# Gated steps per batch instead of per feature half, attention scores of four heads from unstacked q and k, and no transfers inside the kernel

**Profiler page.** The page is one execution under the profiler, slowest core; times in us unless marked ns, Lnnn a source line. Parts: engine busy times, 40 slices in busy tenths (PEclk is TensorE's granted clock), DMA queues, the critical chain, the costliest instruction groups (busy, mean ns, idle before and its releaser), DMA issues.

```text
span 251.2 us, 3194 instructions; the slowest of 8 cores (246.8 to 251.2 us)
## 1 busy us (share of the span) xinstructions
PE 186.1 (74%) x1106; PEld 154.6 (62%) x1106; DVE 135.9 (54%) x341; ACT 112.5 (45%) x271; POOL 53.4 (21%) x54
## 2 busy tenths in 40 slices
PE   6796199999999999979259986501969951996540
PEld 6595178878878887869258864301959831683440
DVE  2471444475577387968136589220765850792445
ACT  4452143734554272445137863020774980693110
POOL 1000006590370056570000754200000000030102
PEclk9799569999999999999959999965797995799655
DMA  6978600000000000007910002597380297002212
GB/s 156 243 169 193 204 0 0 0 3 1 1 0 3 0 0 0 3 0 104 127 19 3 0 3 49 98 132 98 68 100 3 47 130 102 17 8 31 81 50 83
DMA packets 11984, 14.63 MB, mean 58 GB/s; under 512 B 960, under 2 KB 8896, under 8 KB 11968
## 3 DMA queue, kind: packets, MB, share of 16 engines
q1 hardware_dynamic: 11968, 14.43, 31.7%
HBM read 6.04 MB, written 1.05 MB: 28 GB/s over the span
## 4 chain that ended last, share of the span: by engine, by line
PE 41%; DMA 27%; SPq 10%; DVE 8%; ACT 4%; POOL 4%; issue 3%; POOLq 0%; DVEq 0%
PE gate_bank L412 31%; DMA aT_parts<-h_lo 7%; DMA spare_b<-w3T 6%; SPq L361 5%; DMA move<-inverse_rows 5%; DMA aT_parts<-h_hi 4%; DMA rhT_parts<-hT_lo 4%; PE gate_bank L541 4%; PE gate_bank L550 3%; SPq L343 2%; DVE hT L776 2%; POOL rhT_parts L923 2%; PE gate_bank L576 2%; SPq L355 1%; POOL kept L934 1%
## 5 line engine op out<-in xcount | busy, mean ns | idle before, releaser
L412 PE MATMUL gate_bank<-aT_parts,w_hi 128*128 128x512 f32 x144 | 49.8, 413 | 7.6 <-DVE aT_parts L702 7.6
L541 PE MATMUL gate_bank<-rhT_parts,aT_parts 96*128 96x256 f32 x64 | 15.7, 355 | 32.4 <-DMA aT_parts<-h_lo 17.3
L412 PEld LDWEIGHTS gate_bank<-aT_parts,w_hi 128*128 128x128 f32 x144 | 28.4, 198 | 14.5 <-DVE aT_parts L702 8.0
L541 PEld LDWEIGHTS gate_bank<-rhT_parts,aT_parts 96*128 96x128 f32 x64 | 11.6, 232 | 35.4 <-DMA aT_parts<-h_lo 17.7
L678 ACT ACTIVATE r_tanh<-r_tanh,stat 128x256 f32<-128x256 f32 x32 | 16.0, 503 | 29.9 <-DVE stat L855 29.9
L855 DVE CUSTOM_DVE_ANT_0 r_tanh<-gate_bank,mask 128x256 f32<-128x256 f32 x32 | 12.4, 418 | 31.3 <-PE gate_bank L541 31.2
L412 PE MATMUL gate_bank<-aT_parts,w_lo 128*128 128x512 f32 x72 | 29.3, 407 | 0.0
L930 POOL TENSOR_SCALAR kept<-z_tanh 128x512 f32<-128x512 f32 x12 | 8.9, 746 | 68.6 <-ACT z_tanh L640 68.6
L923 POOL TENSOR_TENSOR rhT_parts<-rhT,rhT_parts 128x512 fp32r<-128x512 f32 x12 | 16.4, 1382 | 28.3 <-ACT rhT_parts L606 28.3
L953 POOL TENSOR_TENSOR rstd<-var,power 128x2 f32<-128x2 f32 x4 | 3.0, 741 | 84.5 <-DVE var L892 84.5
L412 PE MATMUL gate_bank<-rhT_parts,u_hi 128*128 128x512 f32 x48 | 16.8, 401 | 0.0
(11 more groups left out here) (136 smaller groups left out, 471.8 us busy)
## 6 DMA issues: line engine op xcount, KB each, us to landing
rhT_parts<-hT_hi SPq DMA_DIRECT2D x8, 256.0 KB, 8.7
aT_parts<-h_hi SPq DMA_DIRECT2D x8, 256.0 KB, 6.9
hT<-xT SPq DMA_DIRECT2D x4, 256.0 KB, 6.3
x<-x SPq DMA_DIRECT2D x4, 256.0 KB, 6.9
rhT_parts<-hT_lo SPq DMA_DIRECT2D x4, 256.0 KB, 7.5
aT_parts<-h_lo SPq DMA_DIRECT2D x4, 256.0 KB, 8.0
move<-inverse_rows SPq DMA_DIRECT2D x8, 128.0 KB
out<-x SPq DMA_DIRECT2D x4, 256.0 KB, 3.0
```

The source lines that it names most:

```text
L412: last = nc.tensor.matmul(psum, left_at(left[l], c), right_at(right[r], c), start=(start and n == 0), stop=(stop and n == wanted[-1]), ski ...
L541: last = nc.tensor.matmul(L.score_bank[h % BANKS][:, n * N:(n + 1) * N], queries[:, n * P:(n + 1) * P], keys, start=True, stop=True)
```

**Old kernel.**

- time, median of 3 runs: 252.24 us (251.27 to 253.39)
- span of the profiled execution, slowest core: 251.2 us (cores 246.8 to 251.2)
- TensorE (PE) busy: 186.1 us, 74% of the span
- VectorE (DVE) busy: 135.9 us, 54%
- ScalarE (ACT) busy: 112.5 us, 45%
- GpSimd (POOL) busy: 53.4 us, 21%
- chain that ended last, by engine: PE 41%, DMA 27%, SyncE's queue 10%, DVE 8%

**Reference program.**

```python
h = x
for _ in range(3):
    a_in = einsum('nm,bmd->bnd', adj, h); a_out = a_in      # both matrices are adj
    av = concatenate([a_in, a_out], axis=-1)
    z = sigmoid(lin(av, w3_w, w3_b) + lin(h, u3_w, u3_b))
    r = sigmoid(lin(av, w4_w, w4_b) + lin(h, u3_w, u3_b))
    hv = tanh(lin(av, w5_w, w5_b) + lin(r * h, u5_w, u5_b))
    h = (1.0 - z) * h + z * hv
x = layernorm(x + h)
q, k, v = x @ Wq + bq, x @ Wk + bk, x @ Wv + bv             # 8 heads of 32
scores = q k^T / sqrt(32) + (1 - adj) * -1e9
x = layernorm(x + softmax(scores) v @ Wo + bo)
```

**Patch.**

- Gates: each piece now covers one batch (b) and both feature halves, so the products have 256 columns instead of 512 and there are twice as many of them. The aggregate `a` is cut in two (`a`, `al`). Tanh takes two instructions, one for each half's bias.
- State: it is kept scaled by 2 to the step, so that the new state needs one operation for "keep"; this and the low part of r*h go from GpSimd to VectorE.
- Attention: the stacking transfers go. A score is three accumulating passes over 32 partitions, issued for four heads in turn, each at its own 32 partitions. Four banks are used at once. The inverse sums are fanned out by GpSimd, turned by TensorE and copied by ScalarE (`fan`, `tri`, `spread`), per group of four heads. The bias of v is added to the attention's output instead.
- Order: q, k and v come right behind the steps of a batch, and lane 0 does all its steps first. Output projection, second layer norm and store go by half of the nodes; part of the second norm is on GpSimd.
- Loads: all inputs lie in memory as the tiles want them; x of lane 0 comes first and is turned on the chip.

```diff
-Q_PARTS, K_PARTS = ("hi", "hi", "lo"), ("hi", "lo", "hi")
-STACK = len(Q_PARTS) * HEAD_DIM
-BANKS, RING = 3, 4
-ON_VECTOR = (1, 3, 5)
-WARMING = 9
+RING = 4
+COPIER = "AVAVAVAA"
+NORMALISED_ON_GPSIMD = (0, 1, 2)
+WARMING = 6
 TENSOR_ORDER = in_order("""
-    u:001 u:000 ul:001 u:100 ul:100 ul:000 u:101 a:000 a:001 a:100 a:101 r:000 ul:101 r:100 rl:000 r:001
...
+    xt:0 warm:4 u:000 a:000 al:000 xt:1 a:001 al:001 u:001 ul:000 ul:001 r:000 r:001 rl:000 rl:001 v:000 v:001
+    z:000 z:001 w:000 wl:000 u:100 w:001 wl:001 ul:100 u:101 t:000 ul:101 u:010 t:001 u:011 a:010 al:010
...
+    rl:100 t:021 r:101 rl:101 x1:00 z:100 z:101 q:00 w:100 x1:10 wl:100 k:00 k:10 q:10 vv:00 vv:10 t:100
+    w:101 wl:101 score:00 a:110 al:110 u:110 turn:00 ul:110 r:110 turn:01 turn:02 v:110 turn:03 u:111
...
 DMA_ORDER = in_order("""
-    load:u3 load:xT0 load:xT1 load:adjT load:bias load:x0 load:x1 load:wo load:w4 load:rows load:wv
-    load:adj load:w3 load:u5 load:w5 load:wk load:wq k_sh:00 k_st:00 q_st:00 q_sh:00 inv:00 k_sh:10
-    q_sh:10 k_st:10 q_st:10 k_sh:20 k_st:20 q_sh:20 q_st:20 q_sh:30 q_st:30 k_sh:30 k_st:30 inv:10
-    inv:20 inv:30 store:10 store:00 store:20 store:30
+    load:x0.0 load:u3 load:adjT load:x0.1 load:w4 load:w3 load:bias load:w5 load:u5 load:x1 load:xT1
+    load:hold load:wk load:wq load:adj load:wv load:wo load:rows store:00 store:01 store:10 store:11
+    store:20 store:21 store:30 store:31
 """)
...
-            def gated(name, p, s, c):
+            def turn_x(b):
+                L, beside = lanes[0], lanes[1].gate_bank[2 + b]
+                pe.wait_ge(L.x_loaded[b], 16)
+                for c in range(C):
+                    for n in range(C):
+                        last = nc.tensor.matmul(beside[:, c * N + n * P:c * N + (n + 1) * P],
+                                                L.x[:, n, b * D + c * P:b * D + (c + 1) * P], ident[:],
+                                                is_transpose=True, start=True, stop=True)
+                last.then_inc(x_turned, 1)
+
+            def gated(name, p, s, b):
...
+                def both(psum, weights, right, start=False, part="all"):
+                    for c in range(C):
+                        last = product(psum[:, c * N:(c + 1) * N], weights, right, columns(c), ours,
+                                       start=start and c == 0, stop=False, part=part)
+                    return last
...
                 if name == "z":
                     pe.wait_ge(L.r_tanh_made, one)
-                    product(into[:], weight("w3", s), aT, columns(c), whole,
-                            start=False).then_inc(L.z_prod, 1)
+                    both(into, weight("w3", s), aT).then_inc(L.z_prod, 1)
...
                 if name == "score":
                     if h == 0:
-                        pe.wait_ge(L.stacked, one * (16 * (len(Q_PARTS) + len(K_PARTS))))
...
-                    queries, keys = L.query(h), L.key(h)
                     for n in range(C):
-                        last = nc.tensor.matmul(L.score_bank[h % BANKS][:, n * N:(n + 1) * N],
-                                                queries[:, n * P:(n + 1) * P], keys,
-                                                start=True, stop=True)
+                        for t, (l, r) in enumerate(TERMS):
+                            for k in range(h * HEADS_PER_CHUNK, (h + 1) * HEADS_PER_CHUNK):
+                                last = nc.tensor.matmul(
+                                    L.score_bank[k % HEADS_PER_CHUNK][:, n * N:(n + 1) * N],
+                                    L.of_head(L.qT[slot % PAIR][l], k)[:, n * P:(n + 1) * P],
+                                    L.of_head(L.kT[slot % PAIR][r], k),
+                                    start=(t == 0), stop=(t == len(TERMS) - 1))
                     last.then_inc(L.scored, 1)
...
                 if name == "tri":
-                    pe.wait_ge(L.inverse_made, one)
-                    pe.wait_ge(L.v_made, one)
+                    pe.wait_ge(L.fanned_made, at(GROUPS, h))
+                    wait_copied(pe, L, slot, h * HEADS_PER_CHUNK + 1)
                     for n in range(C):
-                        last = nc.tensor.matmul(L.mix_bank[0:HEADS, n * P:(n + 1) * P],
-                                                L.stat[slot % 2][:, n, 1, :], ident[:],
-                                                is_transpose=True, start=True, stop=True)
+                        last = nc.tensor.matmul(
+                            L.spread_bank[:, n * P:(n + 1) * P],
+                            L.fanned[:, n, h * P:(h + 1) * P], ident[:],
+                            is_transpose=True, start=True, stop=True)
...
+            def tanh(to, bank_of, bias, done, scale=1.0):
+                for c in range(C):
+                    last = nc.scalar.activation(to[:, c, :], bank_of[:, c * N:(c + 1) * N], ACT.Tanh,
+                                                bias=bias[:, c:c + 1], scale=scale)
+                last.then_inc(done, 1)
...
+                if name == "spread":
+                    act.wait_ge(L.inverse_turned, at(GROUPS, h))
+                    wait_ge(act, L.oT_made, at(GROUPS, h - GROUPS))
+                    copy(L.spread_sb[:, h, :], L.spread_bank[:, 0:N], L.spread_made)
...
+                if name == "keep":
+                    dve.wait_ge(L.z_tanh_made, one)
+                    nc.vector.scalar_tensor_tensor(out=of_batch(L.kept, b), in0=of_batch(L.z_tanh, b), scalar=1.0,
+                                                   in1=of_batch(L.hT, b), op0=ALU.subtract,
+                                                   op1=ALU.mult).then_inc(L.kept_made, 1)
...
+                if name == "fan":
+                    pool.wait_ge(L.inverse_made, at(GROUPS, n))
+                    wait_ge(pool, L.inverse_turned, at(GROUPS, n - GROUPS))
+                    stand_alone(pool)
+                    heads = slice(n * HEADS_PER_CHUNK, (n + 1) * HEADS_PER_CHUNK)
+                    nc.gpsimd.tensor_copy(
+                        L.fanned[:, :, n * P:(n + 1) * P].rearrange("p n (h k) -> p n h k", k=HEAD_DIM),
+                        L.stat[slot % 2][:, :, 1, heads].unsqueeze(3).to_broadcast(
+                            [P, C, HEADS_PER_CHUNK, HEAD_DIM])).then_inc(L.fanned_made, 1)
```

More of the change, by code:

```diff
@@ L52 @@
[L52 to L61, removed]
@@ L75 @@
[L75 to L79, removed]
@@ L83 @@
+    exp2:37 copy:34 copy:36 copy:37 spread:31 oT_hi:31
 """)
 VECTOR_ORDER = in_order("""
[L85 to L88, removed]
@@ L173, in build @@
         stored = sem("stored")
+        x_turned, xT_copied = sem("x_turned"), sem("xT_copied")
+        stage = [sb(f"stage{n}", wide) for n in range(3)]
         class Lane:
@@ L403, in product @@
             def product(psum, left, right, left_at, right_at, start=True, stop=True, late=1, part="all"):
-                passes = sorted(((l, r, c) for c in range(C) for l, r in TERMS), key=lambda of: of[late])
+                passes = sorted(((l, r, c) for c in range(C) for l, r in TERMS),
+                                key=lambda of: (of[late], of[1 - late]))
                 whole_of = len(passes)
-                wanted = {"all": range(whole_of), "hi": range(whole_of - C),
+                wanted = {"all": range(whole_of), "hi": range(whole_of - C), "top": range(C),
+                          "under": range(C, whole_of - C),
                           "lo": range(whole_of - C, whole_of)}[part]
@@ L430, in gated, with ours @@
+            def gated(name, p, s, b):
                 L = lanes[p]
-                one, both = C * s + c + 1, C * s + C
-                into, beside = L.gate_bank[c], L.gate_bank[2 + c]
+                one = PAIR * s + b + 1
+                into, beside = L.gate_bank[b], L.gate_bank[2 + b]
                 hT, aT, rhT = (L.hT_hi, L.hT_lo), (L.aT_hi, L.aT_lo), (L.rhT_hi, L.rhT_lo)
-                if name == "u":
-                    pe.wait_ge(L.hT_hi_made, both)
-                    wait_ge(pe, L.z_tanh_made, C * (s - 1) + c + 1)
-                    product(into[:], weight("u3", s), hT, columns(c), whole, stop=False, part="hi")
+                def ours(t, c):
+                    return t[:, c, b * N:(b + 1) * N]
+                def both(psum, weights, right, start=False, part="all"):
[3 more added lines that the diff above has]
+                    return last
+                if name == "u":
+                    pe.wait_ge(L.hT_hi_made, one)
+                    wait_ge(pe, L.z_tanh_made, PAIR * (s - 1) + b + 1)
+                    if (p, s, b) == (0, 0, 0):
+                        pe.wait_ge(hi_ready, order_of["u3"] + 1)
+                        both(into, w_s["u3"], hT, start=True, part="top")
+                        both(into, weight("u3", s), hT, part="under")
+                    else:
+                        both(into, weight("u3", s), hT, start=True, part="hi")
@@ L439, in gated @@
                 if name == "ul":
```

(97 more changed lines are left out.)

533 lines of the change are left out of this document (274 added, 259 removed).

**After the run.** New time over old: 0.763, so faster.

The kernel after takes 192.92 us (median of 4 runs, 191.98 to 195.66) against 252.19 us before (251.27 to 253.39): a ratio of 0.763, 95% interval 0.759 to 0.767. That is 59 us less; the forecast had said 24 us less, 228 us, and its range began at 214 us. In some executions the cores of one die show a lower clock and take longer, and the ratios in this document come from executions without that.

The account below looks back on a forecast made before the run. TensorE was taken as almost never idle up to about 110 us, then starved by transfers. The terms: 252 - 32 - 9 - 4 + 18 + 4 + 6 - 7 = 228 us, range 214 to 243.

Parts of the forecast that it names:

- The waits for transfers: TensorE's waits for q/k stacking and the last batch's inverse row sums go: minus 32 and minus 9 us.
- Gates per batch: On TensorE, 360 gate products of 512 columns become 720 of 256, at 142 instead of 233 ns: plus 18 us.
- Scores: On TensorE, 64 score products become 192: plus 4 us, with four heads likely overlapping; plus 13 us one after another.
- Stalls with two batches in flight: The gate chain shows some stalls with only two batches in flight at first: plus 6 us.
- The start: Large-row loads, with x first and turned on chip, cut the 7.6 us start wait by 4 us, no more.
- The clock: TensorE, waiting less, keeps its higher clock, and batches 0 and 1 do attention under the second pair's gates: minus 7 us.
- VectorE's two operations: Two operations move from GpSimd to VectorE, adding 18 us there, most hidden in its idle 115 us.

**Why the kernel got 59 us faster and not 24 us.**

The main cause is that TensorE, which sets the time, stopped waiting for transfers. It was idle 65.1 us of 251.2 us before and 14.0 us of 190.2 us after. With q and k read in place and the inverse row sums spread by the engines, and nothing else changed, the kernel took 222 us instead of 252 us. With the gates' weights also loaded first it took 0.845 of the time before, 213 us on the scale of 252 us. The kernel after is at 0.763, 192 us. The 20 us in between are, by TensorE's busy time (195.9 against 176.2 us), almost all the score products. Read in place but head by head, six products of one head take 0.90 us alone; with four heads next to each other the 24 products take 0.94 us. Over the whole trace the 192 score products kept TensorE busy 26.1 us in the one kernel and 7.9 us in the other, which is 18.2 of the 19.7 us. Before, stacked, a head's two products took 0.24 us, or 7.7 us for 32 heads at that price. So, as far as the traces tell, the heads side by side are what made reading in place nearly free; a kernel that differs in this alone was not run.

The forecast's steps, one by one:

- **The waits for transfers, minus 41 us: right.** Removing them alone took TensorE's idle time down by 40.9 us, 32.8 us of it with the transfers that stacked q and k (forecast: 32) and 8.1 us with those of the inverse sums (forecast: 9). The forecast took the 9 us from one transfer on the last batch's chain; in the trace they are two waits of TensorE, 4.9 us for the last batch but one and 3.5 us for the last. The time fell by 31 us and not by 41, as the scores read in place one head at a time cost part of it.
- **Gates per batch, plus 18 us: wrong, the largest miss.** The step took 142 ns for a product of 256 columns. Cutting every gate product of the kernel before in two cost 0.9 us. The mechanism that was forecast (twice the products, each with its weight load) is there, but the price was misread. It came from a piece of the chain in which twelve products took 1.70 us, and that piece follows a wait, so it holds the whole run of one product (0.38 us for the first) besides the steps of about 0.12 us from each product to the next. The price of the wide product, 233 ns, came from a piece between other products, which holds the steps alone. Read in the same way the narrow one takes 118 ns, half of the wide one. The clock was not the reason: it was 1.00 in both pieces. Comparing two pieces measured from different points made a cost out of nothing.
- **Scores, plus 4 us: too high.** 24 products of four heads take 0.94 us, so the 192 products cost 7.5 us, as the 64 stacked ones did (7.7 us), and about 0.2 us behind each group of four. The forecast had hedged between overlap and none; the heads overlapped, in a group's 0.94 us against 0.90 us for one head. With the heads kept apart by a product on all 128 partitions in front of each, every head took 0.90 us again, and the kernel after took 246 us; that time also holds the added products and a clock of 0.866.
- **Stalls with two batches in flight, plus 6 us: wrong.** In the kernel after only the first pair is worked on from about 31 to 64 us, and TensorE is busy 10.00 us of each 10 us from 30 to 60 us. The chain of one batch's step hides behind the other's products.
- **The start, minus 4 us: too low.** The order of the loads alone was worth 7 us. The forecast counted half of the wait of 7.6 us and not the ten microseconds behind it, in which the clock was 0.70. It also called TensorE almost never idle up to 110 us, but TensorE was idle 11.5 us of the first 50 us.
- **The clock, minus 7 us: too low.** The mean clock went from 0.871 to 0.981. It is TensorE's busy time that tells: it fell by 9.9 us, although the narrow products were worth plus 1 us and the scores about nothing. Most of that fall is then the clock's; no run took the clock apart from the rest.
- **VectorE's two operations, nothing added: right.** VectorE's busy time rose from 135.9 to 143.8 us, and it was hardly waited for: the longest wait of TensorE for it in the kernel after is 0.5 us.

Taken together, the forecast's sum had idle time falling by 39 us (41 + 4 - 6) and busy time rising by 15 us (18 + 4 - 7). It fell by 51 us and by 10 us. The miss of 37 us is 25 us of busy time, most of it the price of the narrow products, and 12 us of idle time.

The new order of the work left little trace beyond that (3.4 us less idle time than in the old order without transfers), but it had to be good. With the same pieces and all attention behind all gates the kernel took 243.5 us: 29 us more of idle time, and 22 us more of busy time at a lower clock. How much of the 49 us a better list for that order would win back was not tried, nor were the scaled state, the move of two operations to VectorE, the new layout of the inputs and the output projection by halves tried by themselves. GpSimd's 1382 ns for the low part of r*h became 695 ns on VectorE, and VectorE's total rose by 8 us only.

By the Trainium skill, "TensorEngine Tiling (Array Packing)", section "Key Properties", tiles operate independently and a change of tiling mode drains TensorE. The traces agree with both. Four heads on different 32 partitions take the time of one (0.94 against 0.90 us). And there is a price at each change: six products of one head take 0.90 us where six of 118 ns would be 0.71 us, and twelve products on 128 partitions behind a head take 1.61 us instead of 1.42 us, so about 0.2 us on the way in and 0.2 us on the way back.

**What to carry to other kernels.**

Before you subtract the prices of two shapes, read both in the same way: from the start of one product to the start of the next, inside a stretch without a wait and at the same granted clock. A piece of the chain that begins behind a wait holds one product's whole run, which made twelve products a fifth too dear here (1.70 against 1.42 us). When the engine that sets the time loses its waits, count twice: the idle time, and the busy time that it spent at a low clock behind each wait. Products on 32 partitions each are nearly free in fours and expensive alone, so group them and let nothing on 128 partitions stand between them.

**What the runs showed of the hardware that was not expected.**

- The order within a group of products on different 32 partitions did not matter. Listed head by head (three of one head, then three of the next), the first products of all four heads still started within 0.03 us of each other.
- TensorE's granted clock also fell in a kernel in which it was hardly idle. With the heads kept apart by added products it was idle 11 us of 245 us, and yet its mean clock was 0.866, and 0.57 from 200 to 225 us with 24.25 us busy of 25. Products on 32 partitions one at a time, with the changes between them, were what that kernel had more of; what exactly let the clock fall was not settled.
- A float32 identity product of 128 columns between heads took 0.42 us of the chain (two instructions in the trace) and 0.22 us behind other products on 128 partitions, where turns by the identity in a row take 0.11 us an instruction (eight in 0.87 us).
